# Graph network on one core: spreading the last layer's node steps, and moving their first normalisation to ScalarE

### Which function is being tuned?

```python
m = concatenate([x[src], w], 1)
h_N = segment_sum(relu(m @ W1.T + b1), dst)
x = layernorm(x + relu(concatenate([x, h_N], 1) @ W2.T))
h = x
for l in range(3):
    q, k, v, skip = (h @ W[l] + b[l] for each of the four)
    logits = sum(q[dst] * k[src], -1) / sqrt(128)
    alpha = softmax of logits over the edges of one dst
    h = segment_sum(alpha[:, None] * v[src], dst) + skip
    if l < 2: h = relu(h)
out = layernorm(x + h)
```

### What does the change do?

In the last layer the node steps stand in iterations -4 to -1 and then in two of every three (i % 3 != 2) up to the layer's end, 44 instead of 38. The last stage is left with 12 node steps instead of 18. For node steps of the last layer and the last stage, the first normalisation x1 = (yb - mean) * inv no longer runs as four VectorE instructions. VectorE makes xbias = -mean * inv in one small instruction, and ScalarE computes yb * inv + xbias in four activations at the end of its node step; TensorE's transpose of x1 and VectorE's next write into yb wait for a new semaphore of ScalarE.

```diff
-NODE_END = [10] * (LAYERS - 1) + [34]
 def layer_nodes(l):
-    return range(FIRST, NODE_END[l])
+    if l < LAYERS - 1:
+        return list(range(FIRST, 10))
+    return [i for i in range(FIRST, LAYER_END[l]) if i < 0 or i % 3 != 2]
...
+        act_x1 = sem("act_x1")
+        xbias = sb("xbias", [P, 2, J])
...
+        def scaled_by_act(i):
+            return isinstance(i, int) and i >= LAYER_NODES[-1]
+        def scaled_count(i):
+            return i - LAYER_NODES[-1] + 1
...
 # TensorE, node_pe
-                pe.wait_ge(dve_node, step_at(t + 2, X1_STEP))
+                if scaled_by_act(t + 2):
+                    pe.wait_ge(act_x1, scaled_count(t + 2))
+                else:
+                    pe.wait_ge(dve_node, step_at(t + 2, X1_STEP))
...
 # ScalarE, end of node_act
+            if on(2) and scaled_by_act(i):
+                act.wait_ge(dve_node, step_at(i, X1_STEP))
+                for j in range(J):
+                    op = nc.scalar.activation(x1[:, (u - 2) % 4, j, :], yb[:, u % 2, j, :], ACT.Identity,
+                                              scale=ri[:, (u - 7) % 4, 1, j:j + 1], bias=xbias[:, u % 2, j:j + 1])
+                op.then_inc(act_x1, 1)
...
 # VectorE, node_zy
                     dve.wait_ge(pe_y, count(0, i - 1))
+                    if on(3) and scaled_by_act(i - 1):
+                        dve.wait_ge(act_x1, scaled_count(i - 1))
...
 # VectorE, node_norm
-                if on(2):
+                if on(2) and scaled_by_act(i):
+                    op = minus_mean(xbias[:, u % 2], mv[:, r, 1], ri[:, (u - 7) % 4, 1])
+                elif on(2):
                     for j in range(J):
                         op = nc.vector.tensor_scalar(x1[:, (u - 2) % 4, j, :], yb[:, u % 2, j, :], mv[:, r, 1, j, 0:1],
                                                      ri[:, (u - 7) % 4, 1, j:j + 1], ALU.subtract, ALU.mult)
...
 # layer_steps
-                if i >= NODE_END[l]:
+                if i not in layer_nodes(l):
                     step(i, lambda s: on[s + 8], (0, 0, lambda s: False))
```

### Where does the old version spend its time?

The page is one execution under the profiler, slowest core; times in us unless marked ns, Lnnn a source line. Parts: engine busy times, 40 slices in busy tenths (PEclk is TensorE's granted clock), DMA queues, the critical chain, the costliest instruction groups (busy, mean ns, idle before and its releaser), DMA issues. The chain is left out here.

```text
span 2525.2 us, 52346 instructions
## 1 busy us (share of the span) xinstructions
PE 2135.2 (85%) x14280; PEld 1693.0 (67%) x14280; DVE 1929.5 (76%) x9387; ACT 1598.7 (63%) x3550; POOL 1523.4 (60%) x1577
## 2 busy tenths in 40 slices
PE   5699889989989998996989989889899997588770
PEld 4477777777777777775666666666657776477670
DVE  5556655658888898986978877877879997499890
ACT  2367666668677777776645567555577774088871
POOL 3767777750677777770477732677515556426776
PEclk8899999999999999999979999899999997599995
DMA  4786767665555666557468875588855554365661
GB/s 106 95 178 172 174 163 182 162 170 153 144 148 157 148 156 150 156 149 84 134 167 242 236 204 154 164 225 239 229 161 171 165 159 134 98 165 182 207 184 40
DMA packets 618804, 410.87 MB, mean 163 GB/s; under 512 B 141048, under 2 KB 548703, under 8 KB 618523
## 3 DMA queue, kind: packets, MB, share of 16 engines
q1 hardware_dynamic: 567915, 331.18, 48.8%
q0 software_dynamic: 50176, 75.81, 13.2%
q10 hardware_dynamic: 432, 0.60, 0.1%
HBM read 213.57 MB, written 195.34 MB: 162 GB/s over the span
## 5 line engine op out<-in xcount | busy, mean ns | idle before, releaser
L1078 POOL DMA_INDIRECT er<-u,gi x588 | 565.9, 962 | 482.0 <-DMA gi<-srcslot_d 240.3
L488 ACT ACTIVATE ob<-zb,fbias,ri 128x128 f32<-128x128 f32 x784 | 320.7, 482 | 14.5 <-DMA out_rows<-ob 13.0
L1060 POOL DMA_INDIRECT er<-in_x,gi x196 | 187.1, 955 | 149.4 <-DMA gm<-in_xsrc_idx 74.3
L1092 POOL DMA_INDIRECT out_rows<-hT,logit_c x196 | 195.3, 996 | 135.1 <-issue 132.1
L541 DVE TENSOR_TENSOR zb<-bank,x 128x512 f32<-128x512 f32 x196 | 134.3, 685 | 171.6 <-issue 128.4
L1039 POOL DMA_INDIRECT er<-in_x,gi x196 | 189.5, 967 | 103.4 <-issue 59.2
L764 DVE SCALAR_TENSOR_TENSOR g1T<-bseg,g1T,bank 128x128 f32<-128x128 uint8 x567 | 196.3, 346 | 46.3 <-PE bank L1298 22.2
L1043 POOL DMA_INDIRECT map_d<-slot_all,idx_all x196 | 193.4, 987 | 59.7 <-issue 53.6
L1062 POOL DMA_INDIRECT found<-map_d,gm x196 | 189.5, 967 | 62.9 <-issue 57.7
L404 PEld LDWEIGHTS bank<-ws_s,h2T 128*128 128x128 f32 x1568 | 218.5, 201 | 9.4
L580 DVE TENSOR_SCALAR x<-yb,mv,ri 128x128 f32<-128x128 f32 x784 | 223.3, 359 | 0.0
(11 more groups left out here) (242 smaller groups left out, 5415.9 us busy)
## 6 DMA issues: line engine op xcount, KB each, us to landing
xr<-in_x SPq DMA_DIRECT2D x196, 256.0 KB
u<-e SPq DMA_DIRECT2D x196, 256.0 KB
out_rows<-ob SPq DMA_DIRECT2D x196, 256.0 KB
hs_d<-er SPq DMA_DIRECT2D x147, 256.0 KB
u<-r SPq DMA_DIRECT2D x98, 256.0 KB, 5.0
hr<-hs_d SPq DMA_DIRECT2D x98, 256.0 KB, 3.9
bseg<-seg_d SPq DMA_DIRECT2D x147, 128.0 KB
msg_d<-mrow SPq DMA_DIRECT2D x49, 256.0 KB
```

The lines of the kernel that those rows point to most:

```text
L488: op = nc.scalar.activation(ob[:, k, j, :], zb[:, u % 4, j, :], ACT.Identity, scale=ri[:, u % 4, 0, j:j + 1], bias=fbias[:, u % 4, j:j + 1])
L1078: gp.indirect_dma_start(er[:, k, j, 0:D], None, U[l], bass.IndirectOffsetOnAxis(gi[:, k, j:j + 1], 0)).then_inc(ag_in[k], 16)
L1092: gp.indirect_dma_start(out, bass.IndirectOffsetOnAxis(scat_all[:, t * J + j:t * J + j + 1], 0), hT[:, t * T + j * P:t * T + (j + 1) * P], ...
```

### How fast was the old version?

| | us |
|---|---|
| median of three runs (2522.56 to 2532.0) | 2529.11 |
| profiled execution, its own time | 2527.04 |
| its span in the trace | 2525.2 |
| TensorE busy | 2135.2 (85%) |
| VectorE (DVE) busy | 1929.5 (76%) |
| ScalarE (ACT) busy | 1598.7 (63%) |
| GpSimd (POOL) busy | 1523.4 (60%) |

### What did the forecast say?

VectorE was taken to pace iterations with node steps, GpSimd's gathers the rest of the last layer and its stores the last stage. Some 22 us from the layer plus 13 from the last stage made 35 us: 2493 us, range 2464 to 2520.

### Did it help?

Slower: a run takes 1.0% more time than it did.

The kernel became slower: 2553.79 us median (2551.82 to 2559.87) against 2529.21, a ratio of 1.0102 with a 95% interval of 1.0088 to 1.0115. The profiled execution took 2550.74 us, its span 2548.9 us against 2525.2, so the two traces show 23.7 us of the loss.

The account below looks back on a forecast made before the run.

Parts of the forecast that it names:

- VectorE paces the iterations with node steps, so relieving it helps.: Last layer, node steps running: VectorE, busy 98.24 of 100 us, sets the pace; moving normalisation off saves it 1.14 us each.
- Three iterations with two node steps cost 15.3 us, handovers included, so the edge iterations shrink from about 300 us to 250.: Last layer: ScalarE 13.3, VectorE about 13, GpSimd 14.1 us, 15.3 with handovers instead of 19.7; 49 edge iterations take 250 us.
- TensorE's half clock was given to the old bare half of the layer alone.: Last layer: TensorE falls to the half clock once the 38 node steps are used up; no size given for the new mixture.
- Seven node steps behind the last gather, bound by ScalarE, cost 25 us more.: End of the last layer: seven node steps stand behind the last gather, bound by ScalarE, costing about 25 us more.
- the 22 us that the sum took: Last layer as a whole: it gains some 22 us while doing six node steps more.
- Of six node steps fewer in the last stage, 13 us reach the end.: Last stage: GpSimd's 196 stores, 1.29 us each, 253 us in all, limit the saving to about 13 us.
- The strongest way to a slower end: Node steps: ScalarE and VectorE form a loop of 8 us per step, 44 steps lose the gain, 2545 us; slower 0.06.

### Why was the prediction wrong?

2493 us were forecast, 1.4% faster; the kernel took 2553.8 us, 1.0% slower. Two causes share the loss, each shown by undoing it alone. With the normalisation put back on VectorE the kernel took 1.0028 of the time before instead of 1.0102: **ScalarE's four extra instructions per node step cost 0.7%, about 19 us.** With the node steps behind the last gather left to the last stage, and all else changed, it took 1.0029: **the node steps behind the last gather also cost 0.7%.** With both undone, so that only the spreading within the edge iterations was left, it took 0.9976. The idea of the spread was worth 6 us; what came with it cost 32. (Added to the kernel with the spread within the edge iterations alone, either cause costs 0.5%, and the second one added then costs 0.7%; the difference is not clear of the noise, some 0.15% either way for each ratio.)

*VectorE paces the iterations with node steps, so relieving it helps.* This step failed first. VectorE was busy 98.24 of 100 us, but TensorE 94.99 at full clock. Both were full, and with 1 us less for VectorE a softmax-free iteration took the same 5.79 us: over two of them TensorE was busy 11.44 of 11.58 us. Only behind a bare iteration did the relief show, 5.8 us against 6.3 in the same spread with the normalisation on VectorE. The Trainium skill, "Perfetto Trace Analysis", section "Identifying the Most-Contended Engine", calls the engine of highest occupancy the most contended, says to optimise it first, and judges TensorE by other measures than its matmul busy time. Here that pointed at VectorE (TensorE's weight loads were busy 71.02 of the 100 us), and the interval of 5.79 us did not move: in this case the matmul busy time was the warning.

*Three iterations with two node steps cost 15.3 us, handovers included, so the edge iterations shrink from about 300 us to 250.* This is the term that broke the forecast: from the layer's first logits to its last, three iterations took 17.9 us on average, 293 us for the 49. The work of VectorE and ScalarE was sized rightly: for three iterations 13 and 13.3 us were forecast, and they were busy for 13.3 and 13.6. GpSimd's share was not. Its 14.1 us came from counting 17 gathers in 20 us, but back-to-back gathers start 1.25 us apart, which is 15.0 us for three iterations and 245 us for all 49. So 15.3 us left only 0.3 us for all handovers, and the measured 17.9 us lie 2.9 us above GpSimd's own pace. The 300 us of the kernel before were also too long: counted by logits, its 48 intervals took 280.5 us, which is 286 for 49 iterations, so that 36 us and not 50 stood between it and 250.

The sum compared the totals of the engines. It left out that the softmax is a chain in which VectorE, ScalarE and TensorE wait for each other in turn, and that ScalarE's piece of it stands in ScalarE's queue behind the node work of the iteration before. The 12 intervals without softmax work became 6.8 us shorter than before, the 36 with it 13.4 us longer. In one iteration of the kernel after, from 2131 to 2141 us, the new scaling adds 1.63 us ahead of a table load of 1.28 us, the exponential, and a second table load of 1.28 us for the next root; VectorE then waited 1.60 us, TensorE up to 1.19 us at a time. ScalarE was busy for only 217 of the 288 us from first to last logits, and still its time counted: four idle scalings of the same size that nothing waited for lengthened that stretch by 10.3 us, the real ones by 14.2 us, both against the same spread with the normalisation on VectorE. So ScalarE's time in the queue alone brings most of this loss; what the extra handover costs was not separated from what VectorE's relief gave back. Where the node steps stood in a row as before, the same move cost only 5.2 us of that stretch and 0.28% of the whole, 7 us, with VectorE's waits for the exponentials as long as in the spread (13.0 against 12.6 us). Why the spread makes the loss larger stays open.

The Trainium skill, "ScalarE: Activation LUTs", section "What ACT_TABLE_LOAD costs", gives 1283 ns for a load and about 1380 ns more for a drain. The traces agree on the load, 1.28 us each time; they show no drain beside it (the scaling ended at 2133.82, the load began at 2133.84 and ended at 2135.12, the exponential began at 2135.13), so by this measurement a switch cost 1.28 us.

*TensorE's half clock was given to the old bare half of the layer alone.* The sum put it at nothing for the new mixture. Over 100 us in the middle of the layer the granted clock fell from 1.00 to 0.91; ahead of one such fall, at 2138 us, TensorE was busy only 1.19 and 1.10 of 2 us, while it waited for ScalarE and VectorE. A product that takes 1.02 us at 2.4 GHz took 2.04 us at 1.2 GHz behind it. Over the whole stretch from first to last logits the clock nevertheless rose, from 0.87 to 0.91 with the whole change and to 0.96 with the normalisation left on VectorE, as the old bare half at 0.50 was gone. How much of the 14.2 us that ScalarE's part cost is clock and how much the waits themselves was not separated.

*Seven node steps behind the last gather, bound by ScalarE, cost 25 us more.* The number held: the time from the last logits to the first store grew by 26.0 us, and fell back by 22.8 us when those steps were moved to the last stage. The reason held only in part: ScalarE was the busiest engine there (75 of 82 us), but with the normalisation on VectorE that time was still 79.2 us, against 82.9 with the whole change and 56.9 before, so most of this cost comes from the place of the steps, not from the engine. In the prediction's own terms these 25 us already stood against 13 us won in the last stage, a loss that the edge iterations' 50 us were to carry; those 50 never came. (And 50 less 25 are 25, not the 22 us that the sum took.)

*Of six node steps fewer in the last stage, 13 us reach the end.* 9.1 us did. There GpSimd issues 196 stores, which start 1.28 us apart when nothing holds them and so take 251 us alone; the time from the first to the last was 268.0 us with 18 node steps and 258.9 with 12. A node step costs 1.5 us in that place and some 3.3 us (22.8/7) between the last gather and the first store. Moving steps out of a stage that is nearly at its own limit, to a place with nothing else to do, was a loss by itself.

*The strongest way to a slower end* was named with 2545 us: ScalarE and VectorE waiting for each other inside each node step, at 8 us a step. The engine and the side were right, the form was not. Node iterations rose to 6.94 us, not 8, and the softmax-free ones not at all; the loss sits in the softmax's chain and behind the last gather. A chance of 0.06 for it was far too small, since the sum put ScalarE at 13.3 us and GpSimd at 14.1 us of 15.3 with no row for how these follow one another.

### What carries over to other kernels?

Before moving work from a full engine, look for the second one that is nearly full: TensorE at 95% busy left VectorE's relief next to nothing to win. Size a link that issues one thing after another by the time from start to start where nothing holds it: counting 17 gathers in a window made 1.25 us into 1.18. An engine with idle time on average still lengthens a chain when the new work stands ahead of the chain's link in its in-order queue, so such work belongs behind the link or where no chain passes (neither was tried here). And ask of filler work what it costs where it stands now: here 1.5 us a step under GpSimd's stores against 3.3 us on the bare path from the last gather to the first store.

### What did the runs show of the hardware that was not expected?

TensorE's granted clock fell from 2.4 to 1.2 GHz in a stretch, from the last layer's first logits to its last, in which TensorE was busy for 85% of the time. In two-microsecond windows of the kernel after it stood at 1.00 up to 2138 us, at 0.65 in the next and at 0.50 from 2140 to 2142 us; TensorE had been busy 1.19 and 1.10 of 2 us in the two windows ahead of the fall:

```profile
2134.00:2136.00 2.00, 1.19 (x11) 1.02 (x10) 0.52 (x3) 1.97 (x4) 0.00 (x0) 1.00 0.85 266
2136.00:2138.00 2.00, 1.10 (x2) 0.27 (x2) 1.90 (x4) 1.99 (x4) 1.11 (x2) 1.00 0.12 31
2138.00:2140.00 2.00, 1.72 (x6) 1.08 (x7) 2.00 (x10) 2.00 (x5) 1.70 (x2) 0.65 0.22 66
2140.00:2142.00 2.00, 2.00 (x10) 1.30 (x9) 1.20 (x13) 1.10 (x4) 0.97 (x2) 0.50 0.16 37
```

Each line gives the busy time of TensorE's matmuls, its weight loads, VectorE, ScalarE and GpSimd, then the granted clock, the share of DMA and its GB/s. ScalarE is busy throughout the first two windows, while TensorE waits for it and for VectorE behind it. With the normalisation left on VectorE the clock fell too, but less (0.96 from first to last logits against 0.91), so ScalarE's extra work has a part in the falls and is not their only cause.
